# Head sums read in one go behind the third mask, and the reset gate's fold moved behind the bias fold

### What does this kernel compute?

```python
# layer 0: graph attention on h = relu(layernorm(x))
h = (x @ W_w.T + W_b).reshape(Bn, H, D)              # Bn = 2048, H = 8, D = 32
s_src = jnp.einsum('bhd,d->bh', h, a_src)
s_dst = jnp.einsum('bhd,d->bh', h, a_dst)
e = leaky_relu(s_src[:, None, :] + s_dst[None, :, :], 0.2)
e = jnp.where(adj[:, :, None] == 0, -1e9, e)
attn = softmax(e, axis=1)
x = x + elu(jnp.einsum('ijh,jhd->ihd', attn, h).reshape(Bn, H * D))
# layer 1: agg = mask @ x / deg ; relu(concat(x @ W_self + b_self, agg @ W_nb + b_nb) @ W_comb + b_comb)
# layer 2: the same shape with at most 64 neighbours
# layer 3, five times:
s_in, s_out = state @ in_W.T + in_b, state @ out_W.T + out_b
a = concatenate([Af @ s_in, AfT @ s_out, state], -1)
r, z = sigmoid(a @ r_W.T + r_b), sigmoid(a @ z_W.T + z_b)
h_hat = tanh(concatenate([Af @ s_in, AfT @ s_out, r * state], -1) @ h_W.T + h_b)
state = (1 - z) * state + z * h_hat
```

### Which lines change?

The three reductions of a finished head stand together behind the next head's mask of tile 2; before, the second and third stood behind the mask of tile 3. The reset gate's fold (16 products of 256 columns and 16 of one column, in f32) no longer stands behind tile 9 of the last head but behind the bias fold, ahead of the folds of the other two gates.

```diff
@@ TensorE
                     if h == H - 1 and t == 0:
                         combined_tensor()
-                    if h == H - 1 and t == 9:
-
-                        pe.wait_ge(wc_lo, 2)
-                        fold_gate(0, STGA[:, 6:8])
                     if t in SUM_AT[h]:
...
             pe.wait_ge(b1_in, 16 * 2)
+
+            pe.wait_ge(wc_lo, 2)
             for m in range(2):
                 for k in range(K):
                     t_.matmul(PS[0:1, 7, 0:D], b_col[:, (m + 1) * K + k:(m + 1) * K + k + 1],
                               STGA[:, 2 + m, k, :], start=(m == k == 0), stop=(m == 1 and k == K - 1))
 
+            fold_gate(0, STGA[:, 6:8])
             pe.wait_ge(wf_in, 16 * 4)
             pe.wait_ge(t_sum, 3 * H - 2)
             fold_gate(1, STGB[:, 0:2])
@@ VectorE
                     if h >= 1:
                         if t == 2:
-                            head_sums(h - 1, 0)
+
+                            for part in range(3):
+                                head_sums(h - 1, part)
                         if t == 3:
-                            head_sums(h - 1, 1)
-                            head_sums(h - 1, 2)
                             for m, t_read in enumerate(READ_AT[h - 1]):
                                 if t_read >= T:
                                     base_sums(BASE_AT[h - 1] + m, *BASES[h - 1][m])
```

### What did one profiled run look like?

One profiled execution on the slowest core, in us unless ns is written; L12 is line 12 of the kernel. 1 busy time (PEld: TensorE's weight loads), 2 busy tenths in 40 slices (PEclk: granted clock), 3 DMA queues, 4 the chain that ended last, 5 costly groups with the idle time before them and its releaser, 6 DMA issues.

```text
span 1036.8 us, 17395 instructions
## 1 busy us (share of the span) xinstructions
PE 993.4 (96%) x7189; PEld 586.5 (57%) x7189; DVE 725.1 (70%) x1216; ACT 510.9 (49%) x712; POOL 30.0 (3%) x52
## 2 busy tenths in 40 slices
PE   3978999999989999999999999999999999999998
PEld 2628999999944664664444444444444444444445
DVE  5797999999789684395468446863488247934676
ACT  5578799999471171282344223432344224422344
POOL 4021100000000000000000000000000000000000
PEclk9999999999989999999999999999999999999999
DMA  8920112221150030033002400240013201232002
GB/s 153 108 88 2 43 42 75 81 94 30 34 119 14 2 67 16 1 57 107 1 11 46 87 1 1 46 81 17 1 32 72 41 1 21 57 67 82 1 0 82
DMA packets 106889, 48.67 MB, mean 47 GB/s; under 512 B 90037, under 2 KB 103738, under 8 KB 105786
## 3 DMA queue, kind: packets, MB, share of 16 engines
q1 hardware_dynamic: 103738, 43.36, 17.0%
q0 software_dynamic: 2304, 4.20, 4.1%
q10 hardware_dynamic: 768, 0.00, 0.0%
HBM read 34.88 MB, written 4.26 MB: 38 GB/s over the span
## 4 chain that ended last, share of the span: by engine, by line
PE 72%; DVE 11%; ACT 3%; issue 2%; DVEq 0%; ACTq 0%
PE ps L829 22%; PE ps L821 15%; PE ps L817 15%; PE ps L571 11%; PE ps L622 4%; DVE arena L1476 3%; PE ps L755 3%; DVE arena L1463 2%; DVE arena L1408 1%; PE ps L712 1%; ACT arena L533 1%; PE ps L965 1%; PE ps L626 0%; DVE arena L1414 0%; ACT arena L1108 0%
## 5 line engine op out<-in xcount | busy, mean ns | idle before, releaser
L829 PE MATMUL ps<-arena 128*128 128x512 fp8e4 x1120 | 243.7, 379 | 2.0 <-issue 1.8
L1108 ACT ACTIVATE arena<-arena 128x2048 fp8e4<-128x2048 f32 x96 | 184.1, 1989 | 8.1 <-PE ps L755 6.6
L829 PEld LDWEIGHTS ps<-arena 128*128 128x128 f16 x1120 | 109.2, 98 | 134.8 <-issue 1.5
L817 PE MATMUL ps<-arena 128*128 128x512 f16 x720 | 175.0, 379 | 0.0
L821 PE MATMUL ps<-arena 128*128 128x512 f16 x720 | 175.0, 379 | 0.0
L1749 DVE SCALAR_TENSOR_TENSOR ps<-degb,vcol,ps 128x512 f32<-128x512 f16 x120 | 89.3, 752 | 61.4 <-PE ps L821 61.4
L755 PE MATMUL ps<-arena 128*128 128x132 f16 x2048 | 126.4, 222 | 5.6 <-DVE arena L1408 5.3
L755 PEld LDWEIGHTS ps<-arena 128*128 128x128 fp8e4 x2048 | 120.8, 98 | 7.4 <-DVE arena L1408 5.2
L817 PEld LDWEIGHTS ps<-arena 128*128 128x128 f16 x720 | 70.5, 98 | 84.9
L821 PEld LDWEIGHTS ps<-arena 128*128 128x128 f16 x720 | 70.5, 98 | 84.9
L571 PE MATMUL ps<-arena 128*128 128x512 fp8e4 x512 | 112.8, 384 | 3.2 <-DVE arena L517 3.2
(11 more groups left out here) (160 smaller groups left out, 973.5 us busy)
## 6 DMA issues: line engine op xcount, KB each, us to landing
arena<-source_scores SPq DMA_DIRECT2D x8, 1024.0 KB, 4.8
arena<-in_adj_t POOLq DMA_DIRECT2D x16, 256.0 KB, 20.3
arena<-arena SPq DMA_TRANSPOSE x160, 2.5
arena<-in_x SPq DMA_DIRECT2D x2, 1024.0 KB, 7.6
residual<-arena SPq DMA_DIRECT2D x1, 2048.0 KB, 7.7
arena<-residual SPq DMA_DIRECT2D x1, 2048.0 KB, 8.3
out<-arena SPq DMA_DIRECT2D x8, 256.0 KB, 2.2
arena<-in_l_r_t SPq DMA_DIRECT2D x3, 256.0 KB, 6.4
```

Source lines behind the costliest of these rows:

```text
L817: t_.matmul(PS[:, bank, :], WQG[gate][:, a, k, o], QT[:, b, k, c * CH:(c + 1) * CH], start=(k == 0 and a == b == 0), stop=False)
L829: mm = t_.matmul(PS[:, bank, :], left(i, s), right(i), start=(first and i == i0 and s == 0), stop=(i == i1 - 1 and s == 1), skip_group_che ...
L1108: a_.activation(MS[:, n % NM, :], SBC[h % 2], ACT.Relu, scale=BIG, bias=BIGS[:, h, t:t + 1], saturate=False).then_inc(y_act, 1)
```

### What were the times without the change?

| what | value |
|---|---|
| time, median of 3 runs | 1038.07 us (1038.06 to 1040.8) |
| time of the profiled execution | 1038.7 us |
| its span | 1036.8 us |
| TensorE (PE) busy | 993.4 us, 96% |
| VectorE (DVE) busy | 725.1 us, 70% |
| ScalarE (ACT) busy | 510.9 us, 49% |
| chain that ended last | PE 72%, DVE 11%, ACT 3% |
| first and last product of the heads (L755) | 80.8 us, 278.7 us |

### What was expected?

TensorE was taken to set the pace in the heads and behind them. Neighbour sums starting 5.4 us earlier plus about 1 us of clock gave 6.4 us in all, so 1031.7 us, range 1028.5 to 1035.5.

### Faster or slower?

The kernel now needs 0.7% less time.

The kernel with the change took 1032.16 us (median of 4 runs, 1031.89 to 1032.67), the kernel before 1039.43 us beside it (4 runs, 1038.06 to 1041.18). The ratio is 0.993, with a 95% interval of 0.9909 to 0.995. The difference is 7.3 us, 5.2 to 9.5 by the interval. The runs of the kernel before spread more, with mean granted clocks of 0.992 to 0.998 in 26 further runs against 0.998 to 1.0 after.

What follows compares the result with a forecast made beforehand.

Steps and rivals of the forecast that it cites:

- Without the fold the last six tiles can run at the masks' pace: Last head: without the reset gate's fold (5.2 us), the last six tiles end at 271 to 273 instead of 278.9.
- The strongest way to be wrong: Last head: masks come no earlier than products did, fold adds 5.2 us against 3.7 idle, about 1041.5 us; chance of slower 0.05.
- Behind the head TensorE becomes later than the chain of sums and norm: Behind the last head: from about 271.5 bias fold and three folds take 17.6 us; neighbour sums near 289, gain 5.4 us.
- the end of the last head: Last head: TensorE goes on to bias fold and three folds from about 271.5; the last six tiles end at 271 to 273.
- About 1 us of the 2 us lost to the clock may come back: Start of the neighbour sums: clock 0.55 for 4.5 us after idle time; without idle about 1 of 2 us lost returns.
- The reductions in one go are worth about 2.5 us: Head starts: without the 0.68 us mask between reductions, tenth products start up to that earlier; 2.5 us of 5.3 us waiting.
- The forecast sum of 6.4 us: Whole kernel: the total gain, carried to the end since later stages wait on TensorE.
- time saved at one head's start came back at the next as a longer wait: Early heads: VectorE itself is late, so part of the reductions' gain returns at the next head; 2.5 us counted.

### Why was the prediction right?

The main cause is the fold's place. Within the last head the reset gate's fold held TensorE for 5.2 us ahead of the last products, and the chain that waits for these (sums, division, norm) then made TensorE idle for 3.24 us ahead of the neighbour sums and run 4.12 us at half clock. Behind the head the same fold runs beside that chain. The move takes no work away: what it saves is the 3.24 us of waiting and the 2.06 us that the half clock cost, together 5.3 of the 6.1 us between the two profiled executions. With the fold moved alone the kernel took 1033.79 us against 1040.11; with the reductions alone 1037.58.

1. *Without the fold the last six tiles can run at the masks' pace.* Right that the masks leave room, though the pace became TensorE's own: the 240 products took 13.98 us in one piece without a wait; before, 8.45 and 5.69 us with the fold between them. The strongest way to be wrong, masks that hold the last head back, did not come: VectorE still waited 1.52 us for the products. (The forecast priced that case with 3.7 us of idle time ahead of the neighbour sums; its row has 3.24.)

2. *Behind the head TensorE becomes later than the chain of sums and norm, and the neighbour sums start near 289, 5.4 us earlier.* Right in kind, too large in size: the chain had its rows ready at 288.41, and TensorE came at 290.42, 4.10 us earlier than before. The step that was mis-sized is the end of the last head, forecast at about 271.5. The products ended at 272.94 instead of 278.90, 5.96 us earlier: the fold gave all its 5.2 us there, but the last head's weight products started only 0.75 us earlier (255.43 instead of 256.18), where the forecast time leaves room for about 2.2. From there bias fold and three folds took 17.5 us, as forecast (17.6).

3. *About 1 us of the 2 us lost to the clock may come back.* Too small: all of it came back. The neighbour sums were busy 110.8 us instead of 112.8. The kernel before with its idle time filled by products that are not needed started the neighbour sums at the same time and had a span 2.0 us shorter, at a clock of 1.00; the kernel after with 3.83 us of waiting put back became 6.1 us slower, with the clock at 0.50 behind the wait. The Trainium skill (TensorE: Matmul & The Clock Gate, section Terms) puts the loss at the throttled time multiplied by the missing share of the clock; the trace agrees, 4.12 us at half clock against the 2.0 us by which the busy time fell.

4. *The reductions in one go are worth about 2.5 us, of a wait of 5.3 us over all heads.* Above what the trace shows. The wait fell by 1.2 us. TensorE's way can be measured from a base product in the first head (L712 at 87.93 before, 88.72 after) to the tenth product of the third head (138.49 and 138.68) and from there to the weight products of the last head (256.18 and 255.43): 50.56 became 49.96 and 117.69 became 116.75, so 0.60 + 0.94 = 1.54 us. The marks, first in the kernel before, then after:

```profile
87.93 2.09 PE L712 MATMUL ps<-arena 128*128 128x132 f16 x32
...
256.18 3.69 PE L722 MATMUL ps<-arena 128*128 128x256 f32 x16
```

```profile
88.72 2.09 PE L712 MATMUL ps<-arena 128*128 128x132 f16 x32
...
255.43 3.69 PE L722 MATMUL ps<-arena 128*128 128x256 f32 x16 [0.42 <-DVE arena L1413]
```

With the reductions alone the same way fell by the same 1.54 us (89.17 to 255.88, 166.71 us instead of 168.25), and the timed 2.2 us (1.2 to 3.1) includes it. In the profiled execution 0.79 us of this is hidden by the later start of 88.72, which comes from low clock in the first head's first products. These run before the first instruction that the change moves (the reductions of the first head, from 110 us on), and the kernel with the fold alone moved, its reductions split, shows a low clock there too (0.68 from 80 to 84 us).

The same marks give the whole account of the traces: -0.79 for the first head's clock, 0.60 + 0.94 for the reductions, 3.35 us from the weight products to the neighbour sums (38.34 less 34.99, which is the idle time and 0.1 us), 2.06 us for the clock behind it, together 6.16 us against 6.1 us between the spans. The forecast sum of 6.4 us was 5.4 for the earlier start and 1.0 for the clock, the reductions being within the first; the traces show 4.10 and 2.06. That the sum came so close is luck: 1.3 us too much and 1.06 too little cancel.

The forecast time, 1031.7 us, is near the measured 1032.16 partly by luck as well. It was counted from 1038.07 us, the median of the first three runs of the kernel before; later medians of the same kernel were 1039.43 and 1040.11, so the timed gain, 7.3 us, is larger than the 6.4 forecast. Where the kernel before loses more in its longer runs is not shown; the traced execution, of 1038.7 us, is one of its shorter ones.

Why the reductions gave less than the wait they shorten: in the early heads VectorE is the later engine, so time saved at one head's start came back at the next as a longer wait for the first reduction, as the forecast said: 1.40 us of waiting at the fourth head, where before there was none. From the tenth product of the fourth head to that of the sixth nothing was gained at all: 46.20 us with split reductions (163.54 to 209.74) and with joined ones (163.35 to 209.55). A new wait also came in: the weight products of the last head now wait 0.42 us for a base sum that VectorE reads behind the mask of tile 3, as it did before, when the wait for the third reduction covered it.

### What carries over to other kernels?

Independent work belongs beside a chain of other engines, not ahead of the product that starts the chain: moved there, work that costs the same holds up nothing until the chain's slack is used up. A wait of TensorE can cost more than its length, so read the granted clock of the window behind it; here a wait of 3.24 us cost 5.3, with the 2.06 us of clock behind it. When a wait is shortened on an engine that others also pace, look whether it returns at the next stage before counting it seven times.

### What did the runs show of the hardware that was not expected?

The low clock also appears in the heads, and there it goes with the split of the reductions. At the start of the third head TensorE waited 1.32 us, did 9 products and waited 0.93 us in the kernel before; the 55 products behind took 4.76 us, and the window this:

```profile
138.49 4.76 PE L755 MATMUL ps<-arena 128*128 128x132 f16 x55 [0.93 <-DVE arena L1408]
```

```profile
138.50:144.00 5.50, 5.50 (x71) 5.50 (x72) 5.50 (x10) 5.50 (x4) 0.00 (x0) 0.73 0.00 0
```

After, with waits of 1.40 and 0.33 us around the 9 products, the same 55 products took 3.34 us:

```profile
138.68 3.34 PE L755 MATMUL ps<-arena 128*128 128x132 f16 x55 [0.33 <-DVE arena L1407]
```

```profile
138.50:144.00 5.50, 5.33 (x91) 5.33 (x92) 5.50 (x10) 5.50 (x5) 0.00 (x0) 1.00 0.00 0
```

All three profiled kernels with split reductions have the drop in this stretch (0.73, 0.69 and 0.74), and all three with joined ones have none. The 55 products thus cost 1.42 us more behind the split reductions. Little of it reaches the end. The tenth product of the next, fourth head came at 163.54 before; after, the head's first products waited 1.40 us for VectorE, and the tenth came at 163.35:

```profile
163.54 3.34 PE L755 MATMUL ps<-arena 128*128 128x132 f16 x55 [0.93 <-DVE arena L1408]
```

```profile
162.35 0.68 PE L755 MATMUL ps<-arena 128*128 128x132 f16 x9 [1.40 <-DVE arena L1407]
163.35 3.34 PE L755 MATMUL ps<-arena 128*128 128x132 f16 x55 [0.33 <-DVE arena L1407]
```

From tenth product to tenth product it is 25.05 us before (138.49 to 163.54) and 24.67 after (138.68 to 163.35), so at most 0.38 of the 1.42 us was left there: VectorE set the pace, and low clock on an engine that would have waited anyway cost little.

The drop in the first head's first products comes and goes: the window from 78 to 90 us shows a clock of 1.00 in the profile before and 0.86 after, with the same products and nearly the same waits in front (1.12 and 1.22 us). Of the four runs after, two had a mean clock of 1.0 and a span of 1029.9 us, the other two 0.998 and 1030.3 and 1030.7. Half a microsecond between two executions of such a kernel may be this alone; only the one of 1030.7 us was traced.
